# Work of the first and last step of an attention and feed-forward kernel is moved between engines and slots

## The edit

First step (`at.k == 0`): VectorE takes the moments of the next x in slot 0 instead of slot 1, ScalarE normalises it in slot 1 instead of 2, and all work on the q, k and v of the next step runs one slot sooner on TensorE, ScalarE, GpSimd and VectorE. ScalarE does two of v's multiplies (batches 0 and 1 of part 0), and it issues the four DMAs of the next k, in slots 4 and 5, which the DMA-issuing engine did behind eight DMAs of q. Last step: ScalarE does three of v's multiplies (batches 0 and 1 of part 0, batch 0 of part 1), and in slots 3 and 4 VectorE takes the rest of the probabilities ahead of its multiply. The steps between are not changed.

```diff
--- before.py
+++ after.py
@@ -244,6 +244,8 @@
         v_rest = sem("v_rest")
         v_diag_ready = sem("v_diag_ready")
         v_diag_first = sem("v_diag_first")
+        v_diag_last = [sem(f"v_diag_last{part}") for part in range(2)]
+        v_diag_open = sem("v_diag_open")
         scored = sem("scored")
         maxed = sem("maxed")
         shifted = sem("shifted")
@@ -406,8 +408,9 @@
                         load_x(at.shift(2))
                     if nxt and s == 5:
                         spread_q(at.shift(1), 0)
-                        spread_k(sp, at.shift(1), 0)
-                        spread_k(sp, at.shift(1), 1)
+                        if at.k:
+                            spread_k(sp, at.shift(1), 0)
+                            spread_k(sp, at.shift(1), 1)
                     if nxt and more and s == 6:
                         load_c(at.shift(2))
                     if cur and s == 7:
@@ -523,10 +526,11 @@
                         outputs(at.shift(-2), 1)
                     if done and s == 7:
                         root(at.shift(-1), mean_var2, x1_var, rstd2, shift2, x1_rstd)
-                    if nxt and s in (3, 4):
-                        rest_of_q(at.shift(1), s - 3)
-                    if nxt and s in (4, 5):
-                        rest_of_k(at.shift(1), s - 4)
+                    ahead = 0 if done else 1
+                    if nxt and s + ahead in (3, 4):
+                        rest_of_q(at.shift(1), s + ahead - 3)
+                    if nxt and s + ahead in (4, 5):
+                        rest_of_k(at.shift(1), s + ahead - 4)
 
             def root_of_last(pr):
                 pool.wait_ge(last_var, 3 * (pr + 1))
@@ -645,15 +649,16 @@
                 act.activation(v_pairs[:, 0, LEFT:LEFT + T, half], ps_m[half][:, :], ACT.Identity,
                                bias=bv_sb[:, half:half + 1]).then_inc(v_out, 1)
 
-            def first_diagonal(at):
+            def diagonal(at, part, b, signal):
 
                 act.wait_ge(vt_ready, at.after(2, 1))
-                act.wait_ge(valued, at.before(8))
-                blocks = slice(NU // 2, NU)
+                if at.k > 0:
+                    act.wait_ge(valued, at.before(8) - (0 if part else 4))
+                blocks = slice(part * NU // 2, (part + 1) * NU // 2)
                 src = v_parts[at.par][:, :, :].rearrange("p a (u h c) -> p a u h c", h=H, c=HD)[:, :, blocks]
                 for a in range(2):
-                    op = act.activation(v_diag[:, a, blocks, :, 0, :], src[:, a], ACT.Copy, scale=batch_of_row[:, 0:1])
-                op.then_inc(v_diag_first, 1)
+                    op = act.activation(v_diag[:, a, blocks, :, b, :], src[:, a], ACT.Copy, scale=batch_of_row[:, b:b + 1])
+                op.then_inc(signal, 1)
 
             def exp_bank(at, k):
                 act.wait_ge(shifted, at.after(8, k))
@@ -705,18 +710,19 @@
                         main_of_x2t(at.shift(-2), 1)
                     if done2 and s in (2, 3):
                         ffn_out(at.shift(-2), s - 2)
-                    if cur and not done and s == 2:
+                    ahead = 0 if done else 1
+                    if cur and not done and s == 1:
                         norm_x(at.shift(1))
                     if cur and s == 7 and at.k + 2 < STEPS:
                         norm_x(at.shift(2))
-                    if nxt and s in (3, 4):
-                        q_taken_out(at.shift(1), s - 3)
-                    if nxt and s in (4, 5):
-                        k_taken_out(at.shift(1), s - 4)
-                    if nxt and s in (5, 6):
-                        v_half_out(at.shift(1), s - 5)
+                    if nxt and s + ahead in (3, 4):
+                        q_taken_out(at.shift(1), s + ahead - 3)
+                    if nxt and s + ahead in (4, 5):
+                        k_taken_out(at.shift(1), s + ahead - 4)
+                    if nxt and s + ahead in (5, 6):
+                        v_half_out(at.shift(1), s + ahead - 5)
                     if nxt and s == 6:
-                        first_diagonal(at)
+                        diagonal(at, 1, 0, v_diag_first)
                     if cur and s == 7:
                         take_out(at, 0)
                     if cur:
@@ -726,6 +732,12 @@
                             take_out(st, o)
                     for st, q in lagged(s, TURN_LAG, cur, done, at):
                         main_of_probs(st, q)
+                    if is_last(at) and s in (3, 4):
+                        diagonal(at, 0, s - 3, v_diag_last[0])
+                    if at.k == 0 and s < 2:
+                        diagonal(at, 0, s, v_diag_open)
+                    if at.k == 0 and s in (4, 5):
+                        spread_k(act, at.shift(1), s - 4)
                     if done and s == 7:
                         norm_x1(at.shift(-1), 0)
                         norm_x1(at.shift(-1), 1)
@@ -736,6 +748,7 @@
                 main_of_probs(last, 1)
                 exp_bank(last, 6)
                 main_of_probs(last, 2)
+                diagonal(last, 1, 0, v_diag_last[1])
                 exp_bank(last, 7)
                 take_out(last, 0)
                 main_of_probs(last, 3)
@@ -846,7 +859,7 @@
 
             def v_diagonals(at, part, batches):
 
-                if batches[0] == 0 or part == 1 and batches[0] == 1:
+                if batches[0] == (1 if part else 2 if is_last(at) or at.k == 0 else 0):
                     dve.wait_ge(vt_ready, at.after(2, 1))
 
                     dve.wait_ge(valued, at.before(8) - (4 if part == 0 and at.k else 0))
@@ -941,16 +954,16 @@
                 for s in slots:
                     if cur:
                         maxima(at, s)
+                    if cur and not done and s == 0:
+                        moments_x(at.shift(1))
                     if cur and not done and s < KC - 1:
                         dequantise(s + 1)
                     if done2 and s == 1:
                         rest_of_x2t(at.shift(-2), 0)
                         rest_of_x2t(at.shift(-2), 1)
-                    if cur and not done and s == 1:
-                        moments_x(at.shift(1))
                     if cur and s == 5 and at.k + 2 < STEPS:
                         moments_x(at.shift(2))
-                    if nxt and s == 5:
+                    if nxt and s == (5 if done else 4):
                         rest_of_v(at.shift(1), 0)
                     if done and s == 0:
                         v_diagonals(at.shift(-1), 1, range(2, 3))
@@ -961,13 +974,18 @@
                     if done and s == 2:
                         turn_v(at, 0)
                         turn_v(at, 1)
-                    if cur and s in (3, 4):
+                    if cur and s in (3, 4) and nxt and done:
                         v_diagonals(at, 0, range(2 * s - 6, 2 * s - 4))
+                    if cur and not done and s in (3, 4):
+                        v_diagonals(at, 0, range(s - 1, s))
+                    if is_last(at) and s in (3, 4):
+                        rest_of_probs(at.shift(-1), s + SLOTS - REST_LAG)
+                        v_diagonals(at, 0, range(s - 1, s))
                     for st, o in lagged_octet(s, SUM_LAG, cur, done, at):
                         invert(st, o)
-                    if nxt and s == 6:
+                    if nxt and s == (6 if done else 5):
                         rest_of_v(at.shift(1), 1)
-                    for st, q in lagged(s, REST_LAG, cur, done and s > 1, at):
+                    for st, q in lagged(s, REST_LAG, cur, done and (s == 2 or s > 2 and nxt), at):
                         rest_of_probs(st, q)
                     if cur and s == 7:
                         v_diagonals(at, 1, range(1, 2))
@@ -997,7 +1015,7 @@
             def ending(last, prev):
                 maxima(last, 5)
                 rest_of_probs(last, 0)
-                v_diagonals(last, 1, range(0, 2))
+                v_diagonals(last, 1, range(1, 2))
                 maxima(last, 6)
                 rest_of_probs(last, 1)
                 invert(last, 2)
@@ -1197,7 +1215,11 @@
             def values(at, q):
                 if q in (0, NQ // 2):
                     pe.wait_ge(v_diag_ready, at.after(2, q // (NQ // 2)))
-                if q == NQ // 2 and not is_last(at):
+                if at.k == 0 and q == 0:
+                    pe.wait_ge(v_diag_open, 2)
+                if is_last(at) and q in (0, NQ // 2):
+                    pe.wait_ge(v_diag_last[q // (NQ // 2)], 1 if q else 2)
+                elif q == NQ // 2:
                     pe.wait_ge(v_diag_first, at.after(1))
                 pe.wait_ge(p_rest, at.after(8, q))
                 if (at.k > 0 or q >= 2) and not (is_last(at) and q >= 6):
@@ -1264,12 +1286,13 @@
                         scores(at.shift(1), 0)
                     if done2 and s in (1, 2):
                         feed_forward(at.shift(-2), s - 1)
-                    if nxt and s in (2, 3):
```

(12 more changed lines are left out.)

## The computation

```python
# x, ctx: (32, 64, 512); 8 heads of 8 channels, a window of 16 columns around each column
h = layernorm(x)                                    # over the 512 columns
q, k, v = Wq @ h + bq, Wk @ ctx + bk, Wv @ ctx + bv # 64 x 64 weights
dots = einsum('bhdt,bhdtw->bhtw', q, k_win) * hd ** -0.5
out = einsum('bhtw,bhdtw->bhdt', softmax(dots), v_win)
x = x + (Wo @ out + bo)
x = x + ffn(layernorm(x))                           # 512 x 512 weight, unpacked from 4 bits in groups of 128 rows
```

## The kernel as it stood

| | before |
|---|---|
| time, median of 3 runs | 308.57 us (308.49 to 309.31) |
| the profiled execution: time, and its span | 308.39 us, 306.5 us |
| TensorE (PE) busy | 276.6 us, 90% |
| VectorE (DVE) busy | 272.6 us, 89% |
| ScalarE (ACT) busy | 221.3 us, 72% |
| GpSimd (POOL) busy | 192.1 us, 63% |
| v's multiplies on VectorE (L856) | 57, 62.9 us, mean 1129 ns |
| share of PE, DVE, ACT in the chain that ended last | 60%, 20%, 5% |

### One profiled run, no edit

The page is one execution under the profiler, slowest core; times in us unless marked ns, Lnnn a source line. Parts: engine busy times, 40 slices in busy tenths (PEclk is TensorE's granted clock), DMA queues, the critical chain, the costliest instruction groups (busy, mean ns, idle before and its releaser), DMA issues.

```text
span 306.5 us, 9641 instructions
## 1 busy us (share of the span) xinstructions
PE 276.6 (90%) x3869; PEld 186.8 (61%) x3869; DVE 272.6 (89%) x489; ACT 221.3 (72%) x428; POOL 192.1 (63%) x158
## 2 busy tenths in 40 slices
PE   6838896799999999999999999999999999689874
PEld 2324454666686668665776577666866676576731
DVE  5598997899989988999899998999898889999774
ACT  4721469578896997699787988698969876556751
POOL 8800696569466894779567956887668944454120
PEclk9975699999999999999999999999999999999999
DMA  4776516733663176605761376337621654000312
GB/s 131 185 142 44 154 15 93 161 80 26 151 96 80 15 131 124 152 0 53 200 110 58 28 182 90 120 23 140 114 73 12 84 101 88 2 2 0 105 72 103
DMA packets 148549, 27.12 MB, mean 88 GB/s; under 512 B 135569, under 2 KB 139797, under 8 KB 148505
## 3 DMA queue, kind: packets, MB, share of 16 engines
q1 hardware_dynamic: 147640, 25.98, 43.9%
q10 hardware_dynamic: 864, 0.53, 0.8%
HBM read 13.91 MB, written 4.19 MB: 59 GB/s over the span
## 4 chain that ended last, share of the span: by engine, by line
PE 60%; DVE 20%; issue 5%; ACT 5%; POOL 4%; SPq 3%; DMA 2%; POOLq 0%; ACTq 0%; DVEq 0%
PE ps_o L1212 11%; PE ps_s L1167 10%; PE ps_m L1231 7%; PE ps_t L1192 6%; PE ps_m L1244 6%; DVE v_diag L856 4%; PE ps_m L1142 4%; PE ps_m L1133 4%; PE ps_m L1125 4%; PE ps_s L1177 3%; PE ps_s L1159 3%; DVE pt L877 2%; ACT att L682 2%; SPq L398 2%; DVE row_max L862 2%
## 5 line engine op out<-in xcount | busy, mean ns | idle before, releaser
L507 POOL TENSOR_TENSOR probs<-probs,inv_sum 128x1024 f32<-128x1024 f32 x32 | 61.2, 1912 | 30.4 <-DVE inv_sum L873 30.4
L1212 PEld LDWEIGHTS ps_o<-pt,v_diag 128*128 128x128 f16 x1488 | 49.7, 98 | 32.2 <-issue 20.7
L856 DVE TENSOR_SCALAR v_diag<-v_parts,batch_of_row 128x2048 f16<-128x2048 f16 x57 | 62.9, 1129 | 0.0
L1167 PEld LDWEIGHTS ps_s<-k_diag,q_diag 128*128 128x128 f16 x1536 | 56.1, 100 | 9.9 <-issue 2.2
L1212 PE MATMUL ps_o<-pt,v_diag 128*128 128x64 f16 x1488 | 53.6, 193 | 8.0 <-DVE pt L877 4.1
L1167 PE MATMUL ps_s<-k_diag,q_diag 128*128 128x64 f16 x1536 | 57.7, 196 | 0.0
L663 ACT ACTIVATE probs<-ps_s 128x512 f32<-128x512 f32 x64 | 38.2, 596 | 23.2 <-PE ps_s L1177 23.0
L682 ACT ACTIVATE att<-ps_o 32x256 f32<-32x256 f32 x124 | 46.1, 371 | 11.7 <-PE ps_o L1212 10.6
L862 DVE TENSOR_REDUCE row_max<-ps_s 128x16 bf16<-128x512 f32 x64 | 43.1, 673 | 6.9 <-PE ps_s L1167 6.9
L501 POOL TENSOR_TENSOR half_sum<-probs 128x512 f32<-128x512 f32 x32 | 42.7, 1334 | 4.1 <-ACT probs L663 4.0
L877 DVE TENSOR_TENSOR pt<-ps_t,pt 128x512 f16<-128x512 f32 x62 | 41.3, 666 | 0.0
(11 more groups left out here) (134 smaller groups left out, 445.1 us busy)
## 6 DMA issues: line engine op xcount, KB each, us to landing
x_sb<-in_x SPq DMA_DIRECT2D x8, 512.0 KB, 4.0
c_sb<-in_ctx SPq DMA_DIRECT2D x8, 512.0 KB, 4.0
xr_sb<-in_x SPq DMA_DIRECT2D x8, 512.0 KB, 3.9
q_diag<-q_parts SPq DMA_DIRECT2D x120, 32.0 KB, 2.5
k_diag<-k_parts SPq DMA_DIRECT2D x28, 128.0 KB, 2.4
result<-x SPq DMA_DIRECT2D x14, 256.0 KB, 2.5
x<-in_L_ffn_qweight SPq DMA_DIRECT2D x4, 256.0 KB, 4.5
k_diag<-k_parts ACTq DMA_DIRECT2D x4, 128.0 KB, 3.7
```

The lines of the kernel that those rows point to most:

```text
L507: pool.tensor_tensor(src, src, inv_sum[:, o % 2, :].unsqueeze(2).broadcast_to([P, CELLS, KB]), ALU.mult).then_inc(normed, 1)
L856: op = dve.tensor_scalar(v_diag[:, :, blocks, :, b, :], src, batch_of_row[:, b:b + 1], None, ALU.mult)
L1167: last = pe.matmul(bank[:, cell:cell + 2 * KB].rearrange("p (b w) -> p b w", b=2), q_diag[:, k // 2, (pr * 2 + qp) * NU // 4 + blk % (NU / ...
L1212: last = pe.matmul(value_banks(at, q // 2)[:, q % 2, cell:cell + 64], v_diag[:, vp, 4 * q + j, half * HH:(half + 1) * HH, :, :] .rearrange ...
```

## Expected

TensorE was taken to bound the middle steps, left alone; the change acts in the first and last, which TensorE doesn't fill. First step 2 us gained, last step 0: 308.6 - 2 - 0 = 306.6 us, between 304.3 and 308.8.

## Timing with the edit

New time over old: 1.0089, so slower.

The changed kernel is slower. It took 311.62 us (median of 20 runs, 308.31 to 312.09), the kernel before 308.38 us in the same measurement; the ratio is 1.0089 with a 95% interval of 1.0076 to 1.0101. The profiled execution took 311.74 us, its span is 309.6 us against 306.5.

The account below looks back on a forecast made before the run.

Parts of the forecast that it names:

- The wait of 2.08 us for k: First step's end: TensorE's wait for the next k at 53.97 us was to vanish, 2.08 us, with k issued sooner from ScalarE.
- two multiplies of 2.74 us together: First step: VectorE loses two multiplies, 2.74 us, not all gained because ScalarE takes them over at 2.20 us each.
- keep the gain: After the first step: TensorE and VectorE, nearly full, keep its expected gain of 2 us, rather than 4.8.
- ScalarE's exponential of slot 7: First step: already late at 53.59 us, estimated to stay between 53 and 55; the second step's second scores bank waits for it.
- The four DMA issues: First step: ScalarE's issues of k were to take about 2.66 us, as now, and fall into a full stretch.
- the bottleneck moves from VectorE to ScalarE: Last step: VectorE saves up to 4 us, but ScalarE's three multiplies fill its 6.7 us idle; gain nothing, give or take 1.
- The other side: First and last steps: ScalarE delays exponentials about half a microsecond, ending grows about 1 us, 309.6 us; slower by over 0.3%: 0.13.

## Afterwards

### Why the prediction was wrong

The forecast was 306.6 us, a gain of 2 us; the change lost 3.2 us of the median. **The main cause: with the q, k and v of the next step one slot sooner, VectorE's list has the rest of v in slot 4, ahead of the row sums and the maxima of slot 5, and v isn't there. VectorE stands 3.65 us, TensorE waits 2.63 us behind it, and TensorE's clock then drops from 2.4 to 1.2 GHz for the stretch from 46 to 52.7 us.** With VectorE's two instructions on v put back one slot, and all else of the change kept, the kernel took 307.73 us instead of 311.62. The price has two parts. With the order of the changed kernel kept, and TensorE given idle products, which nothing reads, inside its waits of the first step (and two ahead of its wait in the last), the clock of the profiled execution stayed up, the second step started 0.12 instead of 1.89 us later than before, and the kernel took 309.23 us. So the low clock costs 1.89 - 0.12 = 1.77 us there. The waits have their own price: with v's order put back the second step starts 0.73 us sooner than before, so at full clock they cost 0.12 + 0.73 = 0.85 us. They use up what the change won, and the low clock makes it a loss.

Point by point:

- *The wait of 2.08 us for k goes.* It went: the changed kernel shows no wait on a DMA at the first scores of the second step. With v's order mended these scores start at 52.06 instead of 53.97 us.
- *VectorE loses two multiplies of 2.74 us together, and this is a term of the gain.* The two multiplies went: the two that are left in the first step's slots 3 and 4 take 2.08 and 0.74 us, the four before took 5.48. That nothing else in VectorE's list would get longer is the step that failed. I counted what left the list and didn't ask whether what was moved forward in it would be ready. The wait for the first half of v grew from 0.48 us (46.18 us in the kernel before) to 3.65 us, more than the two multiplies were worth. It hangs on a chain through three engines: k's rest on GpSimd ends at 40.19 us behind the normalising and q's rest, ScalarE takes out k and then v until 42.28, VectorE follows.
- *TensorE and VectorE keep the gain, because they are nearly full afterwards.* They kept what the first step gave: 1.89 us late at the start of the second step, 2.37 at slot 3 of the last, 0.49 of it from one wait for k's DMA. But it was a loss. The waits and the clock are the terms that the sum had at nothing. The clock appears in no term of it, though the kernel before runs its first step from 20 to 36 us at 0.50. The page "TensorE: Matmul & The Clock Gate" of the Trainium skill (Part 1, What's actually happening) says that "the default state is throttled, and activity releases the throttle"; the trace of the changed kernel agrees, with a clock of 0.50 behind a stretch in which TensorE was busy 1.36 of 4.00 us. What the low clock cost: behind the first gap 24 products of scores cost 1.49 - 0.86 = 0.63 us more and 24 of values 1.44 - 0.86 = 0.58 us, group after group until 52.7 us.
- *ScalarE's exponential of slot 7 stays between 53 and 55 us.* It came at 55.82 us in the changed kernel and, with v's order mended, at 54.22 us. The four DMA issues, counted with 2.66 us, took 2.90 there (0.61, 0.67 and 1.62 for two). ScalarE does limit the first step, and more than the forecast allowed: even then 0.73 of the 2 us reach the second step, and the median is 0.7 us below before, with an interval of the ratio that just includes 1.
- *In the last step the bottleneck moves from VectorE to ScalarE, and nothing is won, give or take 1 us.* This held. ScalarE is busy 14.6 of 16 us, and VectorE 10.7 instead of 15.7: its busy time fell by 5.0 us where up to 4 were counted, and nothing is won by it. With the last step's part alone the kernel took 308.77 us, ratio 1.001 (0.9995 to 1.0025). What I had not seen is again the clock: TensorE waits 2.44 us for ScalarE and then runs at half. In an execution of the kernel with v's order put back the same last step had the same wait and kept the clock, and lost 0.09 instead of 0.91 us between its slots 3 and 7; so 0.82 us are the clock's.
- *The other side: ScalarE pushes each exponential back by half a microsecond, 309.6 us.* The direction was named, not the mechanism. The exponential of slot 5 was even 0.25 us early; what is late is TensorE, through its wait for VectorE: its products for slot 5 start at 45.32 instead of 44.00 us, and its products of values of slot 6 are 1.93 us late (1.90 with the idle products, at full clock, so this part is not the clock's). And the 0.91 us of the last step, near the 1 us named, come from the clock and not from multiplies that don't fit: without the low clock they are 0.09.

What stays open: 0.8 us of the 3.2 are left with the idle products in (309.23 against 308.44 us before). The six runs at a mean clock of 0.975 or more took 308.47 to 308.89 us, the six others 309.57 to 310.31, so most of it may be executions in which the clock still fell; no trace of such an execution is at hand. The mean clock alone doesn't decide it: with v's order put back a run at 0.964 took 307.14 us and one at 0.969 took 308.50. The split in 1.77 and 0.85 us rests on one trace of each kernel. Why the clock falls behind a wait in one execution and not in another, no run here shows.

### What to carry to other kernels

When work is moved forward in an in-order list, the question is not only what it frees but whether its inputs will be there: everything behind it in the list waits too, also work of another step that was ready. Follow the inputs through every engine's list before counting a gain. And price a new gap of TensorE by its length and by what follows: if the clock falls behind it, the products of the next stretch take longer, here 1.6 to 1.9 times as long, which a sum of durations at full clock doesn't have in it. Idle products tell the two apart, so long as they end inside the wait; what the wait itself costs shows only against a kernel that doesn't have it.

### What the runs showed of the hardware

- In the changed kernel a wait of TensorE of 2.63 us in the first step (busy 1.36 of 4 us) and one of 2.44 us in the last were each followed by a stretch at half clock, while the kernel before waited 2.08 us before 53.97 us and kept its clock. With v's order put back the same wait of 2.44 us in the last step left the clock at 1.00 in the profiled execution. So the length of a wait alone doesn't tell.
- The same kernel spends more time at half clock in one execution than in another. Two of the 20 runs of the changed kernel had a mean clock of 0.970 and took 308.31 and 308.72 us, about the time of the kernel before; the eighteen others, at 0.958 to 0.967, took 310.49 to 312.09 us. A single run could have shown either.
- At half clock, 24 products of scores took 1.49 instead of 0.86 us, 1.7 times as long and not twice; two of q's projections (128x512, float32) took 2.06 instead of 1.10 us in the kernel before, and one shift of the scores by the maxima (128x512, bfloat16) 0.61 instead of 0.38.
- VectorE's multiply of 128x2048 took 0.74 us when GpSimd was idle and 2.08 us at 35.99 us, beside GpSimd's normalising multiply of 1.91 us. So what moving one to ScalarE saves depends on GpSimd.
